# Token shift issued one turn ahead, second squared norms behind the first linear product, second turned copy ahead of the fifth exponentials

## The edit

Three things move. The high and the low half of the shift for turn n + 2 are issued by VectorE in the feed-forward of turn n (around its first hidden tile) in place of the shift for n + 2 in the attention of turn n + 1; only the shift for turn 1 stays in an attention. On TensorE the second squared norms of the next turn go behind the first linear product, in place of ahead of it, and in the second step the linear product goes ahead of the gate product. On ScalarE the second turned copy goes ahead of the fifth unit's exponentials.

```diff
@@ -1552,22 +1552,19 @@
                 for j in range(FFT - 1):
                     if j >= 2:
                         now(pe, ge_ready, n, j - 1)
-                    elif next_made is not None:
-                        if j == 0:
-                            now(pe, raw_ready, next_made, 5)
-                            now(pe, raw2_ready, next_made, 5)
-                        else:
-                            now(pe, rk_ready, next_made, 3)
-                    for bank, first, done in ((2 + j % 2, FF, g_done), (4 + j % 2, 0, a_done)):
-                        if j < 2 and bank >= 4 and next_made is not None:
-                            if j == 0:
-                                sum_squares(next_made, 1)
-                            now(pe, raw_ready, next_made, 7 + j)
-                            now(pe, raw2_ready, next_made, 7 + j)
+                    gate, linear = (2 + j % 2, FF, g_done), (4 + j % 2, 0, a_done)
+                    for bank, first, done in (linear, gate) if j == 1 else (gate, linear):
+                        if j < 2 and next_made is not None:
+                            if j == 1 and bank < 4:
+                                now(pe, rk_ready, next_made, 3)
+                            now(pe, raw_ready, next_made, bank + 3)
+                            now(pe, raw2_ready, next_made, bank + 3)
                         if j >= 2 and bank >= 4:
                             now(pe, hidden_ready, n, j - 1)
                         at = first + j * P
                         up_product(bank, lambda r, kt: w1[:, r, kt, at:at + P], first=(at == FF)).then_inc(done.sem, 1)
+                    if j == 0 and next_made is not None:
+                        sum_squares(next_made, 1)
                     if j == 1 and next_made is not None:
                         spread_norms(next_made, 1)
                 now(pe, hidden_ready, n, FFT - 2)
@@ -1721,7 +1718,7 @@
                     rotate(n, g)
                     scale_unit(n, g)
 
-            def queries_and_keys_and_feed_forward(n):
+            def queries_and_keys_and_feed_forward(n, ahead):
 
                 sum_squares(n)
                 with_cosines(n + 1, 1)
@@ -1734,9 +1731,13 @@
                 scale_unit(n + 1, 0)
                 scale_unit(n + 1, 1)
                 with_cosines(n + 1, 2)
+                if ahead is not None:
+                    shift_high(*ahead)
                 hidden_tile(n, 0)
                 with_sines(n + 1, 2)
                 with_cosines(n + 1, 3)
+                if ahead is not None:
+                    shift_low(*ahead[0:2])
                 hidden_tile(n, 1)
                 rotate(n + 1, 2)
                 hidden_tile(n, 2)
@@ -1865,11 +1866,11 @@
                                            ff_cols[:, 16 + ot:17 + ot], mid[:, ot, 1:CHUNK + 1],
                                            ALU.add, ALU.add).then_inc(x_out.sem, 1)
 
-            def transform(n, chunk, layer, more=True):
+            def transform(n, chunk, layer, ahead=None, more=True):
                 middle(n, chunk, more)
                 dve.wait_ge(ffn_in.sem, ffn_in.at(layer, 0))
                 if more:
-                    queries_and_keys_and_feed_forward(n)
+                    queries_and_keys_and_feed_forward(n, ahead)
                 else:
                     sum_squares(n)
                     scale_centred(n)
@@ -1903,15 +1904,15 @@
             queries_and_keys(0)
             attend(0, 1, 0, first=True)
             with dve.Fori(0, CHUNKS - 2) as n:
-                transform(n, n, 0)
-                attend(n + 1, n + 2, 0, last_chunk=n)
-            transform(CHUNKS - 2, CHUNKS - 2, 0)
-            attend(CHUNKS - 1, 0, 1, last_chunk=CHUNKS - 2)
-            transform(CHUNKS - 1, CHUNKS - 1, 0)
-            attend(CHUNKS, 1, 1, last_chunk=CHUNKS - 1, first=True)
+                transform(n, n, 0, ahead=(n + 2, n + 2, 0))
+                attend(n + 1, last_chunk=n)
+            transform(CHUNKS - 2, CHUNKS - 2, 0, ahead=(CHUNKS, 0, 1))
+            attend(CHUNKS - 1, last_chunk=CHUNKS - 2)
+            transform(CHUNKS - 1, CHUNKS - 1, 0, ahead=(CHUNKS + 1, 1, 1))
+            attend(CHUNKS, last_chunk=CHUNKS - 1, first=True)
             with dve.Fori(CHUNKS, TURNS - 2) as n:
-                transform(n, n - CHUNKS, 1)
-                attend(n + 1, n - CHUNKS + 2, 1, last_chunk=n - CHUNKS)
+                transform(n, n - CHUNKS, 1, ahead=(n + 2, n - CHUNKS + 2, 1))
+                attend(n + 1, last_chunk=n - CHUNKS)
             transform(TURNS - 2, CHUNKS - 2, 1)
             attend(TURNS - 1, last_chunk=CHUNKS - 2)
             transform(TURNS - 1, CHUNKS - 1, 1, more=False)
@@ -1992,9 +1993,11 @@
                         .then_inc(oT_hi.sem, 1)
 
                 for u in range(UNITS + 5):
+                    if u == 4:
+                        copy_turned(1)
                     if u < UNITS:
                         softmax(u)
-                    if 3 <= u < UNITS + 3 and (u - 3) % 2 == 1:
+                    if 4 < u < UNITS + 3 and (u - 3) % 2 == 1:
                         copy_turned(u - 3)
                     if u == UNITS + 4 and next_made is not None:
                         values(next_made, 0, n)
```

## The program it belongs to

```python
def _layer(x, wqkv, qs, ksc, wo, lg, lb, w1, b1, w2, b2):
    h = shift_token(x)                 # second half of the columns comes from the token before
    q, k, v = jnp.split(h @ wqkv, 3, axis=-1)
    ...
    q = l2norm(q) * qs
    k = l2norm(k) * ksc
    q, k = rotary_xpos(q, k)
    o = local_attention(q, k, v)       # windows of 128, each sees itself and the one before
    x = x + o.transpose(0, 2, 1, 3).reshape(b, n, INNER) @ wo
    h = shift_token(x)
    h = (h - mu) / jnp.sqrt(var + 1e-05) * lg + lb
    a, g = jnp.split(h @ w1 + b1, 2, axis=-1)
    return x + (a * gelu(g)) @ w2 + b2
```

## Baseline

| what | value |
|---|---|
| median of 3 runs | 1842.94 us |
| the profiled execution's own time | 1844.27 us |
| its span | 1842.5 us |
| TensorE matmuls busy | 1642.9 us (89%) |
| VectorE busy | 1272.8 us (69%) |
| ScalarE busy | 1111.0 us (60%) |
| GpSimd busy | 589.2 us (32%) |
| mean granted clock | 0.969 |
| one steady turn, 694.0 to 769.6 us: length | 75.60 us |
| the same: TensorE, VectorE, ScalarE, GpSimd busy | 72.17, 56.89, 50.84, 24.18 us |
| the same, feed-forward part, 694 to 719 us: TensorE, VectorE busy of 25.00 | 23.62, 22.93 us |
| high half of the shift (L1670), median of 16 | 0.70 us (up to 0.96) |
| low half of the shift (L1675), median of 16 | 1.20 us |

### Its profile

The page is one execution under the profiler, slowest core; times in us unless marked ns, Lnnn a source line. Parts: engine busy times, 40 slices in busy tenths (PEclk is TensorE's granted clock), DMA queues, the critical chain, the costliest instruction groups (busy, mean ns, idle before and its releaser), DMA issues. The chain is left out here.

```text
span 1842.5 us, 35022 instructions
## 1 busy us (share of the span) xinstructions
PE 1642.9 (89%) x11012; PEld 884.5 (48%) x11128; DVE 1272.8 (69%) x2814; ACT 1111.0 (60%) x2406; POOL 589.2 (32%) x791
## 2 busy tenths in 40 slices
PE   3569999959999999999998999999999999788996
PEld 2534444415455454454553535445454454434665
DVE  7744544346868768677694876867769678439986
ACT  4824343436676667666675756766667666537773
POOL 0437575603325133142340513315134142410000
PEclk9889999979999999999999999999999999899998
DMA  3741313141221202213132221221312213410100
GB/s 100 201 133 52 104 52 98 47 103 36 58 46 23 63 17 57 46 23 68 23 81 58 76 58 23 57 46 23 68 23 46 46 27 80 81 35 23 61 32 35
DMA packets 77302, 107.13 MB, mean 58 GB/s; under 512 B 10856, under 2 KB 52920, under 8 KB 76984
## 3 DMA queue, kind: packets, MB, share of 16 engines
q1 hardware_dynamic: 75064, 102.16, 21.9%
q0 software_dynamic: 2176, 4.19, 1.3%
HBM read 57.70 MB, written 14.90 MB: 39 GB/s over the span
## 5 line engine op out<-in xcount | busy, mean ns | idle before, releaser
L2090 POOL TENSOR_SCALAR norm_work<-norm_work,inv_sums 128x256 f32<-128x256 f32 x512 | 259.0, 519 | 229.6 <-DVE inv_sums L1770 228.8
L1980 ACT ACTIVATE norm_work<-masked,neg_top 128x256 f32<-128x256 f32 x512 | 255.1, 499 | 91.0 <-DVE neg_top L1762 81.0
L2098 POOL TENSOR_TENSOR wide<-hidden,wide 128x512 bf16<-128x512 f32 x80 | 108.4, 1355 | 568.0 <-ACT wide L2024 568.0
L1762 DVE CUSTOM_DVE_ANT_0 masked<-banks,mask 128x256 f32<-128x256 f32 x496 | 188.2, 419 | 20.8 <-PE banks L1465 12.8
L1483 PE MATMUL banks<-ident,norm_work 128*128 128x128 f32 x1024 | 154.4, 283 | 26.3 <-POOL norm_work L2090 16.9
L100 PE MATMUL banks<-oT,layer_parts 128*128 128x512 bf16 x448 | 170.6, 381 | 0.8
L99 PE MATMUL banks<-oT,layer_parts 128*128 128x512 bf16 x432 | 164.7, 381 | 4.3 <-issue 2.3
L98 PE MATMUL banks<-oT,layer_parts 128*128 128x512 bf16 x432 | 165.0, 382 | 3.9 <-DVE oT L1835 3.9
L1483 PEld LDWEIGHTS banks<-ident,norm_work 128*128 128x128 f32 x1024 | 111.0, 141 | 77.1 <-POOL norm_work L2090 30.4
L1499 PE MATMUL banks<-wide,V 128*64 128x128 f32 x2048 | 140.5, 279 | 0.0
L1690 DVE TENSOR_TENSOR with_cos<-raw,rope 128x1024 f32<-128x1024 f32 x64 | 92.6, 1446 | 56.1 <-ACT raw L1946 56.1
(11 more groups left out here) (332 smaller groups left out, 3563.3 us busy)
## 6 DMA issues: line engine op xcount, KB each, us to landing
halves_swapped<-raw SPq DMA_DIRECT2D x256, 128.0 KB, 2.3
rope<-in_rope SPq DMA_DIRECT2D x64, 256.0 KB, 4.8
late<-in_weights SPq DMA_DIRECT2D x16, 523.0 KB, 5.2
next_layer<-late SPq DMA_DIRECT2D x16, 261.5 KB, 3.9
tk_x<-in_x SPq DMA_DIRECT2D x8, 512.0 KB, 4.2
layer_parts<-lags SPq DMA_DIRECT2D x8, 512.0 KB, 7.8
gate_branch<-ACC SPq DMA_DIRECT2D x8, 512.0 KB, 3.1
end_loads<-in_x SPq DMA_DIRECT2D x8, 512.0 KB, 3.9
```

What stands on the lines that cost most here:

```text
L1762: v.tensor_tensor_reduce(masked(u, e), ps[:, bank, at:at + 2 * WINDOW], mask_first[:, :] if first and w == 0 else mask[:, :], 1.0, -MASKED ...
L1980: f(probs[:, u % (DEEP + 1), e, :], masked(u, e), ACT.Exp, scale=-1.0, bias=neg_top[:, u % DEEP, e:e + 1], accum_out=sums[:, w, h:h + 1]). ...
L2090: g.tensor_scalar(probs[:, u % (DEEP + 1), e, :], probs[:, u % (DEEP + 1), e, :], inv_sums[:, w, 2 * p + e:2 * p + e + 1], 1.0, ALU.mult, ...
L2098: g.tensor_tensor(hh[:, LO, j, :], hidden[:, j % 2, :], hh[:, HI, j, :], ALU.subtract)\
```

## Expected

TensorE was taken as the bound, with small holes. A net +0.4 us in each of 14 turns (+5.6), less about 0.8 in the fifteenth, made 1842.9 + 4.8, about 1847.7 us; range 1830 to 1857 in 8 of 10 cases.

## On the chip

The kernel now needs 0.65% more time.

The changed kernel takes 1856.28 us, the median of 4 runs (1855.39 to 1858.33), against 1843.15 us before in the same comparison: a ratio of 1.0065, 95% interval 1.0052 to 1.0078.

A forecast was written before the change was run, and what follows sets the result against it.

The forecast's parts named there:

- the low half and the later first gelu make VectorE 1.4 us late: Feed-forward, VectorE: the 1.13 us low half and squared norms starting about 0.3 us later delay all its work behind.
- it still owes 1.2 us at the mask of the fifth unit: Attention: VectorE loses both halves of the shift there, yet remains about 1.2 us late at this mask.
- TensorE's wait of 1.00 us for the last keys' squares: Before the second squared norms: the first linear product, about 1.3 us, fills this wait, and the norms start later.
- the second early scores: Scores needing the last scaled keys: slack 0.63 us, so TensorE arrives about 0.8 us later instead of 1.0 us earlier.
- the copy's wait of 0.58 us: Attention: TensorE's wait for ScalarE's second turned copy goes, but the fifth unit's probabilities release the next transpose.
- these probabilities come 0.75 us later: Attention: the fifth unit's probabilities from GpSimd, which release TensorE's next transpose, come some 0.75 us later than before.
- the smaller waits for GpSimd: Attention, behind the fifth unit's probabilities: these TensorE waits mostly vanish, giving back 0.35 us with looser starts.
- net 0.4 us a turn: Net loss in each of the 14 turns that shift ahead, +5.6 us over all of them.
- the fifteenth turn: The turn that has no shift: forecast to give back about 0.8 us.
- The way to the other side: VectorE's delay never reaches TensorE: some 1.8 us times 15 won, about 1816 us; chance of over 0.2% faster 0.28.

## Afterwards

### Why the direction was right and the size too small

The main cause: the low half of the token shift, 1.13 us on VectorE, was put into the one long stretch of the turn in which VectorE has no gap, the stretch on whose end the length of the turn hangs. With the low half alone put back into the attention (the rest of the change kept) the kernel took 1837.5 us, ratio 0.9959 to the kernel before, where the whole change has 1.0065; a steady turn fell from 76.11 to 74.99 us, by the 1.12 us that this one operation had added. The chain that sets the turn runs: second squared norms on TensorE, logarithm, table load and first gelu on ScalarE, VectorE's stretch from the first hidden tile to the masks of the attention's fifth unit, its exponentials, their reciprocal on VectorE, GpSimd's multiplication, the fifth unit's transpose on TensorE. In all six kernels measured (before, after and four variants) the turn moved with that transpose to within 0.02 us in both layers: from it to the turn's end every steady turn took 32.43 to 32.49 us.

That the time fell inside the range owes something to luck: the net loss forecast was 4.8 us and 13.1 came, and the range, 27 us wide, ended 0.7 us above it.

Point by point:

- Forecast: the low half and the later first gelu make VectorE 1.4 us late, and it still owes 1.2 us at the mask of the fifth unit. The mechanism held; the first mask was 1.41 us late and the fifth unit's mask 1.19. At the second hidden tile the debt was 1.55 us (23.13 against 21.58), and TensorE met it there, in a new wait of 1.63 us, and not at the second early scores (the next turn's, computed inside the feed-forward) as the prediction had it. The outcome at the scores was nearly the forecast one: 0.93 us late, with about 0.8 forecast.
- Forecast: TensorE's wait of 1.00 us for the last keys' squares goes, and yet TensorE comes later to the second early scores. Held, and more: with TensorE's old order put back and the shift kept early, the wait of 1.01 us returned and the turn was 0.40 us shorter, as the squared norms, and with them the first gelu and VectorE's stretch, start 0.41 us earlier in that order. With the shift left in the attention the new order cost nothing and won nothing (75.61 us a turn).
- Forecast: the copy's wait of 0.58 us goes, yet the fifth unit's probabilities release the next transpose. Held: with the copy alone moved, the two waits summed to 1.28 us where they had been 1.30, and the time was the same.
- Forecast: these probabilities come 0.75 us later. Mis-sized in the first layer: 0.50 us, measured at the reciprocal from which they are made. In the kernel before, that reciprocal had stood 0.7 us behind its exponentials, with the shift's cast (its high half) and the masks ahead of it, and taking the cast away gave that back. In the second layer it was 0.77 us (42.23 against 41.46).
- Forecast: behind that transpose the smaller waits for GpSimd mostly vanish, which with looser starts gives back 0.35 us a turn. This is the step that failed. The waits did not shrink: TensorE's waits for GpSimd at the transposes summed to 1.09 us a turn before in the first layer and 1.10 after, and in the second layer rose from 0.84 to 1.09. Without the largest one of each turn, the small ones were 0.37 us a turn before in the first layer and 0.38 in the second, and 0.43 after in both. The forecast had taken them from a total of 10.7 us in 12 turns, less 0.72 us a turn for the largest; but the largest is 0.72 us in the first layer alone and 0.46 in the second, so that total hides how large the small ones are. Behind the fifth unit's transpose nothing was won back: the first layer's turn was 0.51 us late there and 0.49 us late at its end, the second layer's 0.77 us at both.
- Forecast: net 0.4 us a turn, alike in all 14 turns. It was 0.49 in the first layer and 0.77 in the second. That the first layer came out so near is two errors that cancel: the probabilities 0.25 us less late than forecast, and 0.02 us given back in place of 0.35. The prediction read one turn of the first layer and took it for all; the trace of before had turns of two lengths, 75.62 and 75.35 us, as the cast took 0.95 us in one layer's attention and 0.70 us in the other's, and the change makes both 76.1 us.
- Forecast: the fifteenth turn, without a shift, gives back 0.8 us. There was nothing to give back: with the shift left in the attention, where only the closed waits act on this turn, it took 69.91 us against 69.85 before. In the whole change it took 70.31, a loss of 0.46 us: its first hidden tile came 0.78 us later than before, of which 0.41 us is the later first gelu. The other 0.37 us came in all three kernels that issue the high half early (18.54, 18.54 and, in TensorE's old order, 18.13 us after the turn's start, against 17.76 before), and in neither of the two others, though this turn issues no shift; its cause was not found.
- The way to the other side: if VectorE's row has play, the closed waits are worth some 1.8 us a turn, 1816 us in all. No kernel showed it. With the shift left in the attention and the waits of 1.00 and 0.58 us both closed, a turn took 75.61 us; the fastest kernel measured took 1837.5 us, and what it won came from another place (the cast, below).
- The two turns about the change of layer, which load weights, lost 1.10 and 1.25 us; the forecast had no term of their own for them. Most of that goes with the low half too: with it put back in the attention, they took 81.18 and 78.00 us, where the whole change took 82.83 and 79.01 and the kernel before 81.73 and 77.76.

The sum of the turns: 0.5 for each of the first six, 1.10 and 1.25, 0.77 for each of the six of the second layer, 0.46 for the fifteenth, together 10.5 us of the 11.7 us between the two profiled spans, where 4.8 us had been forecast. The other 1.2 us lie ahead of the first of these turns (0.5) and behind the last (0.7).

The high half, mainly a cast of 0.70 us, was well placed. It used idle time of VectorE (1.96 us before the first hidden tile, of which 1.39 is left, with the first gelu 0.42 us later), so that the first hidden tile stands at 18.09 us of the turn with it and at 18.08 without it, and left the attention, where it had stood ahead of the fifth unit's reciprocal. Between the kernel with the shift all in the attention and the one with only the high half ahead, a turn fell from 75.61 to 74.99 us in the first layer and from 75.37 to 74.98 in the second. That gain was in the change as well, and the low half, at 1.12 to 1.14 us a turn, spent it about twice over in the first layer and three times in the second.

A reader may set this beside the Trainium skill, "Perfetto Trace Analysis", section "Identifying Performance Opportunities", which advises to take the most-contended engine, find the gaps on it and make what they wait for start sooner. TensorE is the busiest engine here (89%), and two of its gaps, 1.00 and 0.58 us, were ended in just this way. This case's runs show no gain from that: with both gaps closed and the shift left in the attention a turn took 75.61 us against 75.62, as TensorE then waited at later places for the same chain.

### What to carry to other kernels

A gap on the busiest engine is worth something only if what it delays is waited for later: follow the chain to the next wait of that engine, and if that one grows by what the gap loses, the gap is slack. Before work is moved to another place on an engine, look whether idle time stands behind it and ahead of the next operation on the chain: the high half went ahead of 1.96 us of idle time and was free, the low half, three operations later, cost its full 1.1 us in each steady turn. And read one turn of each kind, since the layers' turns differed by 0.27 us before, a third of what each turn of the second layer then lost.

### What the runs showed of the hardware

VectorE and GpSimd can slow each other when they work side by side. With the shift out of the attention GpSimd's multiplications of the probabilities took 484 ns each on average where they had taken 519 (busy 241.0 us where it was 259.0, for the same 512):

```profile
L2093 POOL TENSOR_SCALAR norm_work<-norm_work,inv_sums 128x256 f32<-128x256 f32 x512 | 241.0, 484 | 236.9 <-DVE inv_sums L1771 236.2
```

Two such multiplications make one unit's probabilities. Of the pairs that stand by themselves in the turns' traces, 181 took 0.94 us before and 28, each beside the cast or the low half, took 1.37 to 1.73 us; after the change all 211 took 0.94 us. Two pairs before, without and with the low half beside them:

```profile
803.93 0.94 POOL L2090 TENSOR_SCALAR norm_work<-norm_work,inv_sums 128x256 f32<-128x256 f32 x2 [0.61 <-DVE inv_sums L1770]
...
805.28 1.73 POOL L2090 TENSOR_SCALAR norm_work<-norm_work,inv_sums 128x256 f32<-128x256 f32 x2 [0.41 <-DVE inv_sums L1770]
```

It goes the other way too. VectorE's product of the raw queries and keys with the cosines took 1.22 us wherever GpSimd was idle (34 times from 620 to 1500 us), and 2.18 or 2.19 us each of the 12 times that GpSimd's work on the first hidden tile (1.40 us) ran beside it.

The Trainium skill, "Trainium Architecture — The Big Picture", section "What this means for kernel authors", says that of the engines only VectorE and GpSimd contend for on-chip memory, over a port pair that they share. The trace agrees that these two do, with 1.73 against 0.94 us; that no others do, no run here shows. The end of this contention in the attention did not shorten the turn: the pair of the fifth unit, the one that the turn waits for, took 0.94 us both before and after. The cast ran beside a pair of GpSimd in both layers before, with GpSimd starting 0.07 us ahead of it both times. It took 0.95 us in the first layer, with 1.37 us for the pair, and 0.70 us in the second, with 1.48 us for the pair; alone, after the change, it took 0.70 us in every turn. So in one layer the cast was slowed as well and in the other only GpSimd; why they differ was not found.
